# A modulated linear layer and a tanh recurrence on one core: another assignment of features to partitions, low parts of the weights in whole operations, and block 0 in another order

## The chip, the cores and the metric

The kernel runs on one core of a Trainium2 chip. The metric is the device time of one execution in microseconds. The kernel before takes 1168.08 us (median of three runs, 1167.4 to 1169.11). The names of the engines in the profile are PE (TensorE, matrix products), PEld (its weight loads), DVE (VectorE), ACT (ScalarE), POOL (GpSimd) and SP (the engine that issues most of the DMAs; SPq is its queue).

## The reference, cut to what matters

x is (32 sequences, 512 times, 512 features), all weights are 512 x 512.

```python
ys = cond * (1 / sqrt(512))
d = rsqrt(einsum('bi,io->bo', ys * ys, w0 * w0) + 1e-8)
x1 = x + einsum('bsi,io->bso', x * ys[:, None, :], w0) * d[:, None, :]
xw = einsum('btd,dh->bth', x1, Wx) + b
h = cond
for t in range(512):                       # one after the other
    h = tanh(xw[:, t] + h @ Wh)
    out[:, t] = x1[:, t] + h
```

## The kernel before, in words

**Tiles.** Time is cut into 32 blocks of 16 steps. A block of x is 512 columns (16 times by 32 sequences) in four chunks of 128 features, which lie on the partitions. x comes from memory with sequences on partitions (x_rows, four quarters of 32 partitions, one for each quarter of the features) and is turned by VectorE's 32 x 32 transposes (turn_in, line 697, two times of all chunks in each). The output is turned back in the same way (turn_out, line 734). With the features of a quarter q in x_rows as (c f), feature 128 q + 32 c + f lies on partition 32 q + f in chunk c; the rows and columns of the weights are permuted to match (load_weight, raw_chunks, part_chunks).

**Precision.** Each product is made of three fp16 products: high by high, low by high and high by low. A high part is a scaled copy rounded to fp16 (ScalarE); a low part is the scaled value minus the high part. For w0 the low part is taken by 16 operations of 128 columns on VectorE (w0_low, line 518). For Wx and Wh ScalarE first writes a scaled fp32 copy (lines 948 and 952), and VectorE subtracts the high part from it (lines 525 and 530).

**Stages.** Blocks -2 and -1 of the program are the setup: scales, layer 0 (x by w0) and layer 1 (x1 by Wx) of block 0. Then block i runs the recurrence of its 16 steps. In a step TensorE does 32 small products (lines 1206 and 1225), VectorE adds xw twice (pre_high line 751, pre_cross line 759), ScalarE does tanh (lines 890 and 891), and VectorE forms h's low part (h_low, line 768). Between the recurrence's products TensorE does the large ones (128 x 512) of layer 0 and layer 1 of block i + 1, six in a step, and the other engines do what they need for them: scale_out (zd, line 708), x1_sum, x1_high and x1_low, xw_out (line 884), scale_in, xs_high and xs_low for block i + 2, the bound on |x| (x_abs_sum line 860, bound) for block i + 3.

**Order.** Every engine runs its own list in order and waits on semaphores. Which operation stands in which step is set by hand, in tables that map a step to operations ("early" is ahead of h_low on VectorE, "late" behind it). Block 0 has tables of its own (FIRST_...), since its predecessor is the setup: in steps 0 to 2 TensorE has no large products in the kernel before, and in steps 3 to 8 second_layer0 gives it eight each. In the last block, where there is no next block, keep_clock puts four products of no use into each step. SP issues the loads and stores in one queue: block_body stores the second half of block i - 1, stores the first half of block i (both wait for turn_out), then loads block i + 4 (line 273), which waits until the buffer of block i + 2 is turned and summed.

## Time and profile before

| | value |
|---|---|
| median of three runs | 1168.08 us |
| profiled execution, its own time | 1172.24 us |
| its span | 1169.8 us |
| busy share PE, DVE, ACT, POOL | 98%, 88%, 65%, 51% |
| chain of waits: PE, DVE, ACT, DMA | 92%, 3%, 2%, 1% |
| granted clock, mean | 0.993 |

The busy share is that of the span. The chain of waits is followed back from the last instruction to what released it. The setup ends and the recurrence's first addition starts at 46.34 us of the span; block 1's starts at 89.57 us. A granted clock of 1.00 is the level of 2.4 GHz, one of 0.50 that of 1.2 GHz.

### The profile page before, as it was taken

The page shows a single profiled execution, that of the slowest core. Times are in us where ns is not written, and L with a number is a line of the kernel's source. Part 1 is how long each engine was busy: PE and PEld are TensorE (multiplying, and loading weights), DVE is VectorE, ACT ScalarE, POOL GpSimd, SP SyncE. Part 2 cuts the span into 40 slices and gives each one's busy share as a digit, 9 for nine tenths or more (in the row PEclk, how much of TensorE's full clock was granted, in tenths as well). Part 3 has the DMA queues.
Part 4 walks back from the last instruction along what each step waited for, and adds up shares of the span by engine and source line. Part 5 has one row for each costly group of instructions (what it writes and reads, how often), then busy time and mean ns, then how long its engine had stood idle before and what let it go on. Part 6 is the DMA issues. An engine that isn't in the chain of part 4 may idle for free.

```text
span 1169.8 us, 48615 instructions
## 1 busy us (share of the span) xinstructions
PE 1147.8 (98%) x19664; PEld 763.6 (65%) x19664; DVE 1030.6 (88%) x4443; ACT 755.3 (65%) x2861; POOL 598.3 (51%) x502
## 2 busy tenths in 40 slices
PE   8799999999999999999999999999999999999997
PEld 5456666666666666666666666666666666666664
DVE  7887999998989998989889889999898999898877
ACT  6875666666666666666666666666666666665542
POOL 0365555565555565554555655555655555555320
PEclk9899999999999999999999999999999999999999
DMA  9212333231233231233232233323123323211111
GB/s 207 49 23 54 74 75 66 64 72 39 58 75 75 57 74 42 53 75 75 64 67 49 51 69 75 74 57 74 41 55 74 74 57 74 58 37 39 39 32 44
DMA packets 140192, 73.45 MB, mean 63 GB/s; under 512 B 7232, under 2 KB 138432, under 8 KB 139968
## 3 DMA queue, kind: packets, MB, share of 16 engines
q1 hardware_dynamic: 139040, 70.22, 27.3%
q8 instruction: 154, 2.52, 0.9%
q14 instruction: 70, 0.57, 0.2%
q10 hardware_dynamic: 928, 0.13, 0.1%
HBM read 36.77 MB, written 33.55 MB: 60 GB/s over the span
## 4 chain that ended last, share of the span: by engine, by line
PE 92%; DVE 3%; ACT 2%; DMA 1%; SPq 1%; issue 1%; POOL 0%; DVEq 0%; ACTq 0%; POOLq 0%
PE rec_ps L1225 20%; PE mm_ps L1076 18%; PE mm_ps L1077 18%; PE mm_ps L1078 18%; PE rec_ps L1206 17%; DMA x_rows<-in_x_dram 1%; DVE pre_hi L751 1%; PE mm_ps L1152 0%; ACT h_parts L890 0%; DVE pre L759 0%; SPq L280 0%; ACT abs_out L860 0%; DVE zd L708 0%; ACT xw L884 0%; SPq L289 0%
## 5 line engine op out<-in xcount | busy, mean ns | idle before, releaser
L890 ACT ACTIVATE h_parts<-pre 128x64 f16<-128x64 f32 x1024 | 254.9, 249 | 390.6 <-DVE pre L759 386.6
L1206 PEld LDWEIGHTS rec_ps<-h_parts,wh_lo 128*128 128x128 f16 x8192 | 279.1, 96 | 134.3 <-ACT h_parts L890 23.3
L751 DVE SCALAR_TENSOR_TENSOR pre_hi<-rec_ps,downs,xw 128x64 f32<-128x64 f32 x1022 | 243.3, 280 | 93.3 <-PE rec_ps L1225 76.5
L1225 PE MATMUL rec_ps<-h_parts,wh_hi 128*128 128x64 f16 x8192 | 322.4, 193 | 0.6 <-issue 0.6
L1206 PE MATMUL rec_ps<-h_parts,wh_lo 128*128 128x32 f16 x8192 | 287.1, 176 | 6.9 <-ACT h_parts L890 5.8
L1225 PEld LDWEIGHTS rec_ps<-h_parts,wh_hi 128*128 128x128 f16 x8192 | 271.4, 98 | 0.7 <-issue 0.7
L768 DVE TENSOR_TENSOR h_parts<-h_ps,h_parts 128x64 f16<-128x64 f32 x1022 | 219.8, 217 | 32.8 <-ACT h_ps L891 8.7
L759 DVE SCALAR_TENSOR_TENSOR pre<-rec_ps,downs,pre_hi 128x64 f32<-128x64 f32 x1022 | 238.8, 276 | 0.0
L335 POOL TENSOR_TENSOR xs<-x_t,ys_unit 128x512 f32<-128x512 f32 x120 | 152.6, 1272 | 150.5 <-ACT x_t L871 150.5
L341 POOL TENSOR_TENSOR xs_lo<-xs,xs_hi 128x512 f16<-128x512 f32 x124 | 143.4, 1159 | 151.4 <-ACT xs_hi L850 151.4
L891 ACT ACTIVATE h_ps<-pre 128x64 f32<-128x64 f32 x1024 | 213.1, 208 | 0.0
L354 POOL TENSOR_TENSOR x_lo<-x,x_hi 128x512 f16<-128x512 f32 x124 | 143.7, 1159 | 128.7 <-ACT x_hi L878 128.7
L1076 PE MATMUL mm_ps<-x_hi,wx_lo 128*128 128x512 f16 x496 | 188.1, 379 | 1.3 <-POOL x_lo L354 1.3
L1078 PE MATMUL mm_ps<-x_lo,wx_hi 128*128 128x512 f16 x496 | 187.9, 379 | 0.0
L1077 PE MATMUL mm_ps<-x_hi,wx_hi 128*128 128x512 f16 x496 | 187.9, 379 | 0.0
L349 POOL TENSOR_TENSOR x<-zd,x_t 128x512 f32<-128x512 f32 x124 | 158.2, 1276 | 48.1 <-DVE zd L708 48.1
L1076 PE MATMUL mm_ps<-xs_hi,w_lo 128*128 128x512 f16 x480 | 182.7, 381 | 0.0
L1077 PE MATMUL mm_ps<-xs_hi,w_hi 128*128 128x512 f16 x480 | 182.3, 380 | 0.0
L1078 PE MATMUL mm_ps<-xs_lo,w_hi 128*128 128x512 f16 x480 | 182.2, 380 | 0.0
L715 DVE SCALAR_TENSOR_TENSOR y_t<-x,x_down,h_ps 128x256 f32<-128x256 f32 (+1 forms) x257 | 121.0, 471 | 0.0
L734 DVE STREAM_TRANSPOSE y_rows<-y_t 128x256 f32<-128x256 f32 x254 | 110.5, 435 | 0.0
L697 DVE STREAM_TRANSPOSE x_t<-x_rows 128x256 f32<-128x256 f32 x256 | 110.2, 434 | 0.2 <-DMA x_rows<-in_x_dram 0.2
(128 smaller groups left out, 1056.6 us busy)
## 6 DMA issues: line engine op xcount, KB each, us to landing
out_dram<-y_rows SPq DMA_DIRECT2D x252, 128.0 KB, 2.4
x_rows<-in_x_dram SPq DMA_DIRECT2D x124, 256.0 KB, 5.5
x_rows<-in_x_dram SPq DMA_DIRECT2D x8, 128.0 KB, 4.0
w_raw<-in_L_cond_weight_dram SPq DMA_DIRECT2D x8, 128.0 KB, 4.6
wx_raw<-in_L_cond_Wx_dram SPq DMA_DIRECT2D x4, 256.0 KB, 6.7
wh_raw<-in_L_cond_Wh_dram SPq DMA_DIRECT2D x4, 256.0 KB, 9.5
out_dram<-y_rows SPq DMA_DIRECT2D x4, 64.0 KB, 1.8
out_dram<-y_rows SPq DMA_DIRECT2D x6, 32.0 KB, 1.6
```

The source lines that it names most:

```text
L335: g.tensor_tensor(xs[:, grp], x_t[:, par, :, grp * GROUP:(grp + 1) * GROUP, :], ys_over_time, ALU.mult).then_inc(xs_ready, 1)
L349: g.tensor_tensor(x1[:, par, m, :], zd[:, m % 2, :], x_t[:, par, m].rearrange("p t b -> p (t b)"), ALU.add).then_inc(x1_ready, 1)
L751: v.scalar_tensor_tensor(out=pre_hi[:, HALVES[half]], in0=rec_ps[half][:, :, 0, 0:B], scalar=first_down[:] if i_is(n, 0) else wh_down, in1 ...
L759: v.scalar_tensor_tensor(out=pre[:, HALVES[half]], in0=rec_ps[half][:, :, 1, 0:B], scalar=first_down[:] if i_is(n, 0) else wh_down, in1=pr ...
L768: v.tensor_tensor(h_parts[:, HALVES[half], 1, :], h_ps[:, HALVES[half], s % (2 * GROUP), :], h_parts[:, HALVES[half], 0, :], ALU.subtract) ...
L890: a.activation(h_parts[:, HALVES[half], 0, :], pre[:, HALVES[half]], ACT.Tanh).then_inc(h_hi_ready[half], 1)
L891: a.activation(h_ps[:, HALVES[half], s % (2 * GROUP), :], pre[:, HALVES[half]], ACT.Tanh).then_inc(h_ready[half], 1)
L1076: mm(mm_ps[m][:], w_l[:, k, cols(m)], v_h[:, k, :], start=(k == 0), stop=False)
L1077: mm(mm_ps[m][:], w_h[:, k, cols(m)], v_h[:, k, :], start=False, stop=False)
L1078: return mm(mm_ps[m][:], w_h[:, k, cols(m)], v_l[:, k, :], start=False, stop=(k == FC - 1))
L1206: mm(rec_ps[half][:, m % 2, 1, 0:B], wh_lo[:, k, cols(m)], h_parts[:, k, 0, :], start=(m % 2 == 0 and k == 0), stop=False, skip_group_chec ...
L1225: last = mm(rec_ps[half][:, m % 2, :, 0:B], wh_hi[:, k, cols(m)], h_parts[:, k, :, :], start=False, stop=(m % 2 == 1 and k == FC - 1), ski ...
```

## The change

**Features.** In a quarter the features in x_rows are now read as (f c): feature 128 q + 4 f + c lies on partition 32 q + f in chunk c. The transposes read x_rows, and write y_rows, with a stride of four fp32 values. The weights' rows are loaded in runs of four (8 KB for a partition of Wx and Wh), and their columns are read with a stride of four.

**Low parts.** With that stride a low part of 512 columns is one operation on VectorE with three-dimensional operands, straight from the raw weight (low_part), for all three weights. The eight scaled copies on ScalarE are gone.

**Order.** The setup's lists on VectorE, ScalarE and TensorE, block 0's tables, GpSimd's list of block 0 and the place of the load in SP's queue are changed. keep_clock reads wx_hi instead of xs_hi and also stands in steps 0 to 2 of block 0. The diff is cut to its core; of block 0's tables a few lines stand for all. Where a table gave one pair for a step it may now give several.

```diff
@@ -86,11 +86,11 @@
         def raw_chunks(w, k):
-            return w[:, k, :].rearrange("p (q m f) -> p m q f", q=NQ, m=FC)
+            return w[:, k, :].rearrange("p (n m) -> p m n", m=FC)
         def part_chunks(w, k):
-            return w[:, k, :].rearrange("p (m q f) -> p m q f", q=NQ, m=FC)
+            return w[:, k, :].rearrange("p (m n) -> p m n", m=FC)
...
@@ -98,7 +98,7 @@
-        x_rows = sb("x_rows", [P, 2, STEPS, FC, SQ])
+        x_rows = sb("x_rows", [P, 2, STEPS, SQ, FC])
         x_t = sb("x_t", [P, 2, FC, STEPS, B])
         xs = sb("xs", [P, NG, FC, GROUP, B])
         xs_hi, xs_lo = (sb(n, [P, FC, COLS], FP16) for n in ("xs_hi", "xs_lo"))
...
@@ tables of block 0 (step: operations), a few lines @@
-        FIRST_SCALE_OUT_EARLY_AT = {6: ((0, 0),), 8: ((1, 1),), 9: ((2, 0),), 10: ((3, 1),)}
-        FIRST_SCALE_OUT_LATE_AT = {6: ((0, 1),), 7: ((1, 0),), 9: ((2, 1), (3, 0))}
-        FIRST_TURN_IN_EARLY_AT = {0: ((1, 1, 1),), 1: ((1, 3, 0),), 2: ((2, 0, 1),), 3: ((2, 2, 0),), 4: ((2, 2, 1),),
-                                  7: ((2, 3, 0),), 13: ((3, 0, 0),), 15: ((3, 2, 0),)}
+        FIRST_SCALE_OUT_EARLY_AT = {6: ((0, 1),), 7: ((1, 1),), 8: ((2, 1),), 9: ((3, 1),)}
+        FIRST_SCALE_OUT_LATE_AT = {5: ((0, 0),), 6: ((1, 0),), 7: ((2, 0),), 8: ((3, 0),)}
+        FIRST_TURN_IN_EARLY_AT = {0: ((1, 2, 0),), 1: ((1, 3, 1),), 2: ((2, 1, 0),), 3: ((2, 2, 1),), 4: ((2, 3, 0),),
+                                  5: ((2, 3, 1),), 15: ((3, 2, 0),)}
...
@@ -260,7 +261,7 @@
                 return slice(q * SQ, (q + 1) * SQ)
             def load_weight(w_raw, w, loaded):
-                rows = w.rearrange("(q c f) n -> q f c n", q=NQ, c=FC)
+                rows = w.rearrange("(q f c) n -> q f c n", q=NQ, c=FC)
                 for q in range(NQ):
                     sp.dma_start(w_raw[quarter(q)], rows[q]).then_inc(loaded, 16)
...
@@ -303,9 +304,9 @@
             def block_body(i, load_next):
                 if not i_is(i, 0):
                     store(i - 1, 1)
-                store(i, 0)
                 if load_next:
                     load(i + 4)
+                store(i, 0)
             for n in range(1, STAGES):
...
@@ -375,17 +376,16 @@
                     return
                 if i_is(i, 0):
                     x1_sum(1, 0, 1)
+                    scale_in(2, 0, 0)
+                    x1_sum(1, 1, 1)
                     x1_low(1, 0, 1)
-                    x1_sum(1, 1, 1)
+                    x1_sum(1, 2, 1)
                     x1_low(1, 1, 1)
-                    scale_in(2, 0, 0)
-                    x1_sum(1, 2, 1)
                     x1_sum(1, 3, 1)
                     x1_low(1, 2, 1)
-                    scale_in(2, 1, 0)
                     x1_low(1, 3, 1)
-                    scale_in(2, 2, 0)
-                    scale_in(2, 3, 0)
+                    for grp in range(1, NG):
+                        scale_in(2, grp, 0)
                     for grp in range(NG):
                         xs_low(2, grp)
                     return
...
@@ -509,25 +509,20 @@
                 dve.wait_ge(xs_hi_ready, grp + 1)
                 v.tensor_tensor(xs_lo[:, :, cols], xs_columns(grp), xs_hi[:, :, cols], ALU.subtract).then_inc(xs_lo_ready, 1)
+            def low_part(w, w_raw, w_hi, w_lo, k, hi_ready, ready):
+
+                dve.wait_ge(hi_ready, k + 1)
+                v.scalar_tensor_tensor(out=part_chunks(w_lo, k), in0=raw_chunks(w_raw, k), scalar=ups[:, w:w + 1],
+                                       in1=part_chunks(w_hi, k), op0=ALU.mult, op1=ALU.subtract).then_inc(ready, 1)
+
             def w0_low(k):
-
-
-                dve.wait_ge(w0_hi_ready, k + 1)
-                for m in range(FC):
-                    part, rows = slice(m * P, (m + 1) * P), w0_raw[:, k, :].rearrange("p (q m f) -> p m q f", q=NQ, m=FC)
-                    v.scalar_tensor_tensor(out=w0_lo[:, k, part].rearrange("p (q f) -> p q f", q=NQ), in0=rows[:, m],
-                                           scalar=w0_up, in1=w0_hi[:, k, part].rearrange("p (q f) -> p q f", q=NQ),
-                                           op0=ALU.mult, op1=ALU.subtract).then_inc(w0_ready, 1)
+                low_part(W0, w0_raw, w0_hi, w0_lo, k, w0_hi_ready, w0_ready)
             def wx_low(k):
-                dve.wait_ge(wx_hi_ready, k + 1)
-                dve.wait_ge(wx_scaled_ready, k + 1)
-                v.tensor_tensor(wx_lo[:, k, :], wx_scaled[:, k, :], wx_hi[:, k, :], ALU.subtract).then_inc(wx_ready, 1)
+                low_part(WX, wx_raw, wx_hi, wx_lo, k, wx_hi_ready, wx_ready)
             def wh_low(k):
-                dve.wait_ge(wh_hi_ready, k + 1)
-                dve.wait_ge(wh_scaled_ready, k + 1)
-                v.tensor_tensor(wh_lo[:, k, :], wh_scaled[:, k, :], wh_hi[:, k, :], ALU.subtract).then_inc(wh_ready, 1)
+                low_part(WH, wh_raw, wh_hi, wh_lo, k, wh_hi_ready, wh_ready)
             def x1_sum(m):
...
@@ -623,24 +618,25 @@
                 xs_low(2)
                 xs_low(3)
                 dve.wait_ge(scale_part[W0], UP_PART)
+                w0_low(0)
                 d_step(0)
-                w0_low(0)
+                w0_low(1)
+                d_step(1)
                 scale_step(WX, 0)
-                d_step(1)
-                w0_low(1)
+                w0_low(2)
+                d_step(2)
                 scale_step(WX, 1)
-                d_step(2)
-                w0_low(2)
+                w0_low(3)
+                d_step(3)
                 scale_step(WX, 2)
-                d_step(3)
-                w0_low(3)
+                bound(0, 6)
                 d_step(4)
-                bound(0, 6)
+                scale_step(WX, 3)
                 d_step(5)
-                scale_step(WX, 3)
+                scale_step(WX, 4)
                 d_step(6)
-                for k in range(4, 7):
-                    scale_step(WX, k)
+                scale_step(WX, 5)
+                scale_step(WX, 6)
                 bound(0, 7)
                 dve.wait_ge(d_part, 7)
...
@@ -695,7 +691,7 @@
                         dve.wait_ge(x1_ready, (n - 1) * FC)
                 ts = slice(grp * GROUP + half * GROUP // 2, grp * GROUP + (half + 1) * GROUP // 2)
                 v.transpose(x_t[:, n % 2, :, ts, :].rearrange("p c t b -> p t c b"),
-                            x_rows[:, n % 2, ts]).then_inc(x_turned, 1)
+                            x_rows[:, n % 2, ts].rearrange("p t f c -> p t c f")).then_inc(x_turned, 1)
             def scale_out(n, m, half):
...
@@ -944,14 +938,6 @@
                         a.activation(part_chunks(wh_hi, k), raw_chunks(wh_raw, k), ACT.Copy,
                                      scale=wh_up).then_inc(wh_hi_ready, 1)
-                    def wx_scale(k):
-                        a.activation(part_chunks(wx_scaled, k), raw_chunks(wx_raw, k), ACT.Copy,
-                                     scale=wx_up).then_inc(wx_scaled_ready, 1)
-
-                    def wh_scale(k):
-                        a.activation(part_chunks(wh_scaled, k), raw_chunks(wh_raw, k), ACT.Copy,
-                                     scale=wh_up).then_inc(wh_scaled_ready, 1)
-
                     act.wait_ge(wx_in, NQ * 16)
                     for k in range(FC):
                         w_abs_sum(WX, wx_raw, wx_lo, k)
@@ -960,25 +946,22 @@
                         w_abs_sum(WH, wh_raw, wh_lo, k)
                     act.wait_ge(bias_in, NQ * 16)
                     a.activation(table_warm[:], bias_t[:], ACT.Tanh)
+                    x_abs_sum(1, 0)
                     act.wait_ge(scale_part[WX], UP_PART)
                     wx_high(0)
                     wx_high(1)
+                    x_abs_sum(1, 1)
                     x1_high(0, 0, 0)
                     wx_high(2)
                     wx_high(3)
                     x1_high(0, 1, 0)
-                    x_abs_sum(1, 0)
+                    x_abs_sum(1, 2)
                     x1_high(0, 2, 0)
-                    x_abs_sum(1, 1)
+                    x_abs_sum(1, 3)
                     x1_high(0, 3, 0)
-                    x_abs_sum(1, 2)
-                    x_abs_sum(1, 3)
-                    for k in range(FC):
-                        wx_scale(k)
                     act.wait_ge(scale_part[WH], UP_PART)
                     for k in range(FC):
                         wh_high(k)
-                        wh_scale(k)
                     for m in range(FC):
                         xw_out(0, m, 0)
                     x_abs_sum(2, 0)
...
@@ -1034,7 +1017,7 @@
                 for k in range(FC):
-                    mm(mm_ps[k][:], w0_hi[:, k, 0:P], xs_hi[:, k, :], start=True, stop=True)
+                    mm(mm_ps[k][:], w0_hi[:, k, 0:P], wx_hi[:, k, :], start=True, stop=True)
             def variance_part(k):
...
@@ -1092,13 +1075,12 @@
                 for m in range(FC):
                     for k in range(FC):
                         mm(mm_ps[m][:], w0_hi[:, k, cols(m)], xs_lo[:, k, :], start=False, stop=False)
+                setup_max_sum(WX)
                 for m in range(FC):
                     for k in range(FC):
-                        pe.wait_ge(w0_ready, FC * (k + 1))
+                        pe.wait_ge(w0_ready, k + 1)
                         last = mm(mm_ps[m][:], w0_lo[:, k, cols(m)], xs_hi[:, k, :], start=False, stop=(k == FC - 1))
                     last.then_inc(z_done, 1)
-                    if m == 0:
-                        setup_max_sum(WX)
             def first_layer1():
...
@@ -1249,7 +1231,13 @@
                 for s in range(STEPS):
                     if rec:
                         step(i, s)
+                    if s in bound_sum_at and i + bound_sum_at[s] < NBLK:
+                        bound_sum(i + bound_sum_at[s])
                     if i_is(i, 0):
+                        if s < 3:
+                            if s == 0:
+                                pe.wait_ge(xw_ready, FC)
+                            keep_clock()
                         second_layer0(s)
                     elif prod and s < STEPS // 2:
                         for m, k in LAYER0_ORDER[2 * s:2 * s + 2]:
@@ -1258,8 +1246,6 @@
                         if s == 0:
                             pe.wait_ge(xw_ready, NBLK * FC)
                         keep_clock()
-                    if s in bound_sum_at and i + bound_sum_at[s] < NBLK:
-                        bound_sum(i + bound_sum_at[s])
                     if prod:
                         for m, k in layer1_at.get(s, ()):
```

VectorE, the end of layer 0's setup, before (w_lo is w0's low part, d_inv, d_var and d_t the demodulation factor, quad_in, maxima and exps the scale of Wx):

```order
L549 RECIPROCAL d_inv<-d_root 128x128
L518 SCALAR_TENSOR_TENSOR w_lo<-w_raw,ups,w_hi 128x128 x4
L449 TENSOR_REDUCE quad_in_wx<-w_abs 128x1
L551 TENSOR_TENSOR d_var<-d_var,d_inv 128x128
L518 SCALAR_TENSOR_TENSOR w_lo<-w_raw,ups,w_hi 128x128 x4
L451 STREAM_TRANSPOSE quad_out_wx<-quad_in_wx 128x32
L551 TENSOR_TENSOR d_var<-d_var,d_inv 128x128
L518 SCALAR_TENSOR_TENSOR w_lo<-w_raw,ups,w_hi 128x128 x4
L453 TENSOR_REDUCE maxima<-quad_out_wx 128x1
L553 TENSOR_SCALAR d_var<-d_var 128x128
L518 SCALAR_TENSOR_TENSOR w_lo<-w_raw,ups,w_hi 128x128 x4
```

The same place in the changed kernel:

```order
L515 SCALAR_TENSOR_TENSOR w_lo<-w_raw,ups,w_hi 128x512
L544 RECIPROCAL d_inv<-d_root 128x128
L515 SCALAR_TENSOR_TENSOR w_lo<-w_raw,ups,w_hi 128x512
L546 TENSOR_TENSOR d_var<-d_var,d_inv 128x128
L449 TENSOR_REDUCE quad_in_wx<-w_abs 128x1
L515 SCALAR_TENSOR_TENSOR w_lo<-w_raw,ups,w_hi 128x512
L546 TENSOR_TENSOR d_var<-d_var,d_inv 128x128
L451 STREAM_TRANSPOSE quad_out_wx<-quad_in_wx 128x32
L515 SCALAR_TENSOR_TENSOR w_lo<-w_raw,ups,w_hi 128x512
L548 TENSOR_SCALAR d_var<-d_var 128x128
L453 TENSOR_REDUCE maxima<-quad_out_wx 128x1
```

Sixteen operations became four, and the first stands ahead of the reciprocal.

TensorE, from the last product of the setup (L1128) into block 0's step 3, before (rec_ps is the recurrence, mm_ps the large products):

```order
L1128 MATMUL mm_ps<-x_hi,wx_lo 128x512 x16
L1206 MATMUL rec_ps<-h_parts,wh_lo 128x32 x16
L1225 MATMUL rec_ps<-h_parts,wh_hi 128x2x32 x16
L1206 MATMUL rec_ps<-h_parts,wh_lo 128x32 x16
L1225 MATMUL rec_ps<-h_parts,wh_hi 128x2x32 x16
L1206 MATMUL rec_ps<-h_parts,wh_lo 128x32 x16
L1225 MATMUL rec_ps<-h_parts,wh_hi 128x2x32 x16
L1206 MATMUL rec_ps<-h_parts,wh_lo 128x32 x16
L1225 MATMUL rec_ps<-h_parts,wh_hi 128x2x32 x16
L1152 MATMUL mm_ps<-xs_hi,w_hi 128x512 x8
```

The same place in the changed kernel (L1020 is keep_clock):

```order
L1110 MATMUL mm_ps<-x_hi,wx_lo 128x512 x16
L1188 MATMUL rec_ps<-h_parts,wh_lo 128x32 x16
L1207 MATMUL rec_ps<-h_parts,wh_hi 128x2x32 x16
L1020 MATMUL mm_ps<-wx_hi,w_hi 128x512 x4
L1188 MATMUL rec_ps<-h_parts,wh_lo 128x32 x16
L1207 MATMUL rec_ps<-h_parts,wh_hi 128x2x32 x16
L1020 MATMUL mm_ps<-wx_hi,w_hi 128x512 x4
L1188 MATMUL rec_ps<-h_parts,wh_lo 128x32 x16
L1207 MATMUL rec_ps<-h_parts,wh_hi 128x2x32 x16
L1020 MATMUL mm_ps<-wx_hi,w_hi 128x512 x4
L1188 MATMUL rec_ps<-h_parts,wh_lo 128x32 x16
L1207 MATMUL rec_ps<-h_parts,wh_hi 128x2x32 x16
```

Four large products stand behind the recurrence's in each of the steps 0 to 2.

SP's queue, before (the loads of blocks 1 to 3 are the x12; each load of a block is four DMAs, each store of half a block four):

```order
L273 DMA x_rows<-in_x_dram 32x16x128 x12
L280 DMA out_dram<-y_rows 32x8x128 x4
L273 DMA x_rows<-in_x_dram 32x16x128 x4
L280 DMA out_dram<-y_rows 32x8x128 x8
L273 DMA x_rows<-in_x_dram 32x16x128 x4
```

And in the changed kernel:

```order
L274 DMA x_rows<-in_x_dram 32x16x128 x16
L281 DMA out_dram<-y_rows 32x8x128 x8
L274 DMA x_rows<-in_x_dram 32x16x128 x4
L281 DMA out_dram<-y_rows 32x8x128 x8
L274 DMA x_rows<-in_x_dram 32x16x128 x4
```

The load of block 4 moved ahead of the first store, and each later load ahead of the store of its block's first half.

## Rows read from the trace of the kernel before

**Rows 1.** Windows over the engines: start:end, length, busy us (instructions), PE clock, DMA share, GB/s.

```profile
46.34:53.53 7.19, 4.46 (x97) 4.14 (x98) 6.75 (x28) 5.83 (x22) 5.47 (x6) 0.56 0.16 40
53.53:57.95 4.42, 4.42 (x45) 2.21 (x43) 1.96 (x8) 2.07 (x9) 2.99 (x3) 0.56 0.84 177
57.95:89.57 31.62, 30.18 (x479) 18.87 (x476) 25.75 (x118) 22.00 (x75) 19.04 (x16) 1.00 0.14 31
89.57:127.89 38.32, 36.27 (x610) 23.88 (x609) 31.34 (x138) 22.94 (x88) 19.29 (x16) 0.96 0.36 74
135.00:169.60 34.60, 34.60 (x611) 23.25 (x609) 31.19 (x137) 22.92 (x88) 19.24 (x17) 1.00 0.29 63
```

**Rows 2.** The timeline of the DMA queue of SP: start us, us, then the instruction.

```profile
84.94 2.06 SPq L273 DMA_DIRECT2D x_rows<-in_x_dram  x4
...
152.59 2.78 SPq L273 DMA_DIRECT2D x_rows<-in_x_dram  x4
...
187.23 2.45 SPq L273 DMA_DIRECT2D x_rows<-in_x_dram  x4
```

**Rows 3.** The timeline of the setup, all engines (in brackets: idle before, releaser).

```profile
24.42 1.13 DVE L518 SCALAR_TENSOR_TENSOR w_lo<-w_raw,ups,w_hi 128x128 f16<-128x128 f32 x4
...
26.89 0.39 PE L1098 MATMUL mm_ps<-xs_hi,w_lo 128*128 128x512 f16 x1 [0.83 <-DVE w_lo L518]
...
28.10 1.33 ACT L940 ACTIVATE wx_hi<-wx_raw,ups 128x512 f16<-128x512 f32 x2 [1.37 <-DVE ups L461]
...
28.50 0.76 DVE L708 TENSOR_TENSOR zd<-mm_ps,zd_factor 128x256 f32<-128x256 f32 x2
...
34.44 0.63 ACT L878 ACTIVATE x_hi<-x 128x512 f16<-128x512 f32 x1 [0.21 <-DVE x L534]
...
36.20 2.55 ACT L948 ACTIVATE x<-wx_raw,ups 128x512 f32<-128x512 f32 x4
...
37.19 0.65 DVE L540 TENSOR_TENSOR x_lo<-x,x_hi 128x512 f16<-128x512 f32 x1
...
39.71 1.29 DVE L525 TENSOR_TENSOR wx_lo<-x,wx_hi 128x512 f16<-128x512 f32 x2
...
43.07 1.38 DVE L530 TENSOR_TENSOR wh_lo<-xw,wh_hi 128x512 f16<-128x512 f32 x2
43.55 2.76 ACT L884 ACTIVATE xw<-mm_ps,bias_t,xw_down 128x512 f32<-128x512 f32 x4
...
46.34 0.48 DVE L751 SCALAR_TENSOR_TENSOR pre_hi<-rec_ps,first_down,xw 128x64 f32<-128x64 f32 x2 [0.89 <-ACT xw L884]
```

**Rows 4.** Groups by line and shape, VectorE: busy us, mean ns; idle before.

```profile
L697 DVE STREAM_TRANSPOSE x_t<-x_rows 128x256 f32<-128x256 f32 x256 | 110.2, 434 | 0.2 <-DMA x_rows<-in_x_dram 0.2
...
L534 DVE SCALAR_TENSOR_TENSOR x<-x_t,x_up,zd 128x512 f32<-128x512 f32 x4 | 3.0, 752 | 0.0
...
L576 DVE STREAM_TRANSPOSE cond_t<-cond_rows 128x128 f32<-128x128 f32 x1 | 0.3, 311 | 5.1 <-DMA cond_rows<-in_cond_dram 5.1
```

**Rows 5.** TensorE in the timeline of block 0, two neighbouring steps.

```profile
62.22 0.55 PE L1206 MATMUL rec_ps<-h_parts,wh_lo 128*128 128x32 f16 x16
...
64.81 0.55 PE L1206 MATMUL rec_ps<-h_parts,wh_lo 128*128 128x32 f16 x16
```

**Rows 6.** The timeline where TensorE or ScalarE stood still, blocks 0 and 1.

```profile
72.94 0.38 PE L1076 MATMUL mm_ps<-x_hi,wx_lo 128*128 128x512 f16 x1 [1.27 <-POOL x_lo L354]
...
76.73 0.66 PE L1206 MATMUL rec_ps<-h_parts,wh_lo 128*128 128x32 f16 x16 [0.17 <-ACT h_parts L890]
...
94.12 0.63 ACT L860 ACTIVATE abs_out<-x_rows 128x512 bf16<-128x512 f32 x1 [2.56 <-DMA x_rows<-in_x_dram]
...
95.04 0.69 PE L1206 MATMUL rec_ps<-h_parts,wh_lo 128*128 128x32 f16 x16 [2.05 <-ACT h_parts L890]
```

**Rows 7.** The timeline of the last block, two neighbouring steps of VectorE.

```profile
1162.23 0.48 DVE L751 SCALAR_TENSOR_TENSOR pre_hi<-rec_ps,downs,xw 128x64 f32<-128x64 f32 x2
...
1164.30 0.48 DVE L751 SCALAR_TENSOR_TENSOR pre_hi<-rec_ps,downs,xw 128x64 f32<-128x64 f32 x2
```

59 lines of the change are left out of this document (29 added, 30 removed).

## The prediction

> **What bounds the kernel now.** I read the windows over the engines first, block by block. In a block of the middle TensorE is busy for the whole window at a clock of 1.00 [rows 1], and the loads of two neighbouring blocks are issued 34.64 us apart [rows 2], so a step takes 34.64 / 16 = 2.165 us. VectorE is busy for 31.19 of 34.60 us there, which leaves 0.21 us of idle time a step. Blocks 2 to 30 are 29 of this kind, 1005 us, and nothing that takes work off VectorE or ScalarE makes them shorter, since TensorE's products are all kept. What can be won lies where TensorE is not dense: in the setup, up to the first addition of the recurrence at 46.34 us [rows 3]; in block 0, 43.23 us from there to 89.57; and in block 1, 38.32 us, 3.68 more than a block of the middle [rows 1]. What can be lost lies on VectorE, in all blocks.
>
> Then the timeline, at the places where TensorE waits. Block 0 has three kinds of loss. In steps 0 to 3 the granted clock is 0.56 on average, close to the lower level of 1.2 GHz: it fell after TensorE had almost nothing to do between two steps, and step 3 with its eight large products takes 4.42 us [rows 1], against 2.59 us for a step with eight of them at 2.4 GHz [rows 5]. In step 9 TensorE waits 1.27 us for x1's low part on GpSimd, and smaller waits follow [rows 6]. In block 1 ScalarE, in its own order, waits 2.56 us for block 4's x (DMA) ahead of a tanh, so the recurrence stands; TensorE waits 2.05 us and goes on at the lower clock [rows 6]. That load was issued only at 84.94 us, behind the store of block 0's first half [rows 2].
>
> **The change, part by part.** All sums are against the profiled execution (1172.24 us, a span of 1169.8 and 2.4 around it). The median of the three runs, 1168.08 us, is 4.2 us below it; I take the differences in microseconds from the one to the other.
>
> *Block 4's load.* In the changed queue it stands ahead of the first store and waits for the last turn of block 2, now in step 5 of block 0, some 60 us into the span. Its data are wanted at the start of block 1, over 20 us later; before, it landed within 10 us of its issue [rows 2, 6]. So block 1's surplus of 3.68 us goes whole, the stretch at the low clock with it. What is late next there is nothing that I can find: block 1 is then a block of the middle. The later loads were never waited for and are issued seven steps earlier; the store behind a load still waits for a later turn (step 12 or 10) than the load does (step 5 or 3), so no store is held up. Gain 3.7 us (bounds 2.0, the wait alone, and 3.7).
>
> *Steps 0 to 3 of block 0.* keep_clock's four products (a large product takes (2.59 - 2.165) / 2 = 0.21 us, from a step with eight and one with six) fill 0.85 us in which TensorE stands anyway. In the last block, where the same products stand, a step takes 2.07 us [rows 7]. But steps 0 to 2 hold nine transposes, and VectorE is busy for 6.75 of their 7.19 us [rows 1]: so they become 6.75 us, a gain of 0.4. Step 3 goes from 4.42 to 2.6 us, a gain of 1.8. Together 2.2 us (bounds: 0, if the clock still falls, and 2.8, if the three steps go to 2.07 us).
>
> *Steps 4 to 15 of block 0.* At full clock and without a wait these are five steps of 2.59 us with eight large products, five of 2.165 with six, and two of 2.165 + 0.64 with nine: 29.4 us, against 31.62 [rows 1]. The new tables take zd of chunk 0 one step earlier (the late part of step 5) and the last one at step 9; GpSimd's list takes x1_low(0) behind x1_sum(1). Followed with 1.27 us for a sum and 1.16 for a low part, each low part is ready over a microsecond ahead of its first product: that of chunk 1 about 8.9 us after step 6's first addition, its product not before 10.4. Gain 2.2 us (bounds 0.9, if half of the waiting comes back elsewhere, and 2.2).
>
> *The setup.* w0's last four operations of 128 columns take 1.13 us together [rows 3]; an operation of the same kind over 512 contiguous columns takes 0.75 us [rows 4]. With that TensorE's wait of 0.83 us for w0's low part goes, and VectorE's chain of small operations that scales Wx ends earlier: the first zd moves from 28.50 [rows 3] to about 26.8 us. ScalarE follows less, since its own list (the sums of |Wh|, a table load, now the sum of |x| ahead of the wait that idled it 1.37 us at 28.10) fills its time: x1's last high part moves from 34.44 to about 34.2. VectorE's last x1_low moves from 37.19 to 35.4, since it no longer has a sum of |x| to wait for. The four low parts of Wx then end at 39.8 instead of 41.0, those of Wh at 43.5 instead of 44.45 (43.07 + 1.38), each at the price of the 0.75 us operation. ScalarE's eight scaled copies are gone (2.55 us for four [rows 3]), so xw_out, which began at 43.55 behind them and whose end at 46.31 held the first addition for 0.89 us, can follow TensorE's four groups and ends near 43.6. What is late next is Wh's low part and four transposes behind it on VectorE (0.36 us each from start to start): the first addition comes at 44.85 instead of 46.34. Gain 1.5 us (bounds: 0.2, if ScalarE's high part decides all that follows, and 2.8, what xw_out alone would give).
>
> *Transposes with a stride of four.* No row of this kernel reads or writes fp32 with that stride, so the price is bounded by neighbours. From 128 columns (311 ns) to 256 (434 ns) a transpose costs 0.96 ns a column [rows 4], one a cycle. The lower end is no change. The upper end is a second pass for each column, 246 ns more for an operation of 256 columns. I take no change: in the kernel before, the other side of the same transpose already has another order (runs of 32 into four chunks) at the same 434 ns. I hold the upper end as a rival, since it is by far the dearest step: 16 transposes a block.
>
> The Trainium skill speaks against the choice: "SBUF — State Buffer", section "Door 1: The DMA port swizzle", says that SBUF is read in lines of 16 bytes and that two accesses to a line are needed to hide its latency, with a penalty where each access goes to a new one. A stride of four fp32 is one access a line. The same passage names four fp32 as how far one may stride for free. No row here shows which holds; by the first reading the sum is the first rival's.
>
> *The rest.* The weights' rows come in longer runs and the bias in fewer pieces. The only waits for DMA in the setup are about half a microsecond each; I count 0 (bounds 0 and 0.5 gained). bound_sum's place changes only step 5 of block 0, by one product of one column.
>
> *Sum.* 3.7 + 2.2 + 2.2 + 1.5 = 9.6 us. The profiled execution would go to 1162.6 us, the median from 1168.08 to 1158.5 us.
>
> **The rivals.**
>
> *First, slower: the stride costs on VectorE.* The recurrence is a chain through VectorE, so what a step lacks there is lost. The tables put two transposes in four steps of a block and one in eight. At 246 ns more each, the four steps lack 2 x 0.246 - 0.21 = 0.28 us, the eight 0.04 us: 1.4 us a block at least, and up to 3.9 us if nothing is hidden. Near the lower end, 1.6 us by 31 blocks is 50 us, and the setup's low and high parts and block 0's transposes add some 6: about 1215 us. For it: VectorE's 88% busy share, idle 0.21 us a step, and the fact that an early transpose stands directly ahead of h_low. Against it: the transpose's insensitivity to the order on its other side. It decides from the point where it eats 9.6 us, 0.31 us a block: four steps that lack 2x - 0.21 give x = 0.14 us, a transpose of 0.58 us. A transpose of 0.48 us would cost nothing.
>
> *Second: block 0 keeps half its loss.* TensorE stands about 0.9 us between Wx's last product and the recurrence, and if the clock falls there, steps 0 to 3 keep most of their 2.2 us; or a wait for the scaled input comes in place of that for x1. For it: the clock fell in this very stretch before. Against it: keep_clock held it at a full 1.00 in the last block. That costs 2 to 4 us: about 1161.5 us.
>
> *Third: the load does not move in effect.* Then block 1 keeps its 3.7 us: 1162.2 us. It would need block 2's last turn or sum to be late by 20 us; nothing speaks for it.
>
> **How the numbers follow.** Forecast 0.66, first rival 0.13, second 0.18, third 0.03. The likeliest case gives 1158.5 us, its own range 1156.5 to 1160.5. The range for 8 in 10 holds the second and third too and leaves out the first, whose end is unbounded for this purpose: 1154.5 to 1164.5 us. What a measurement of this kernel can tell from no change is about 0.2%, 2.3 us. Faster by more than that: 0.86 (the forecast, the other two but for 0.01). Within it: 0.03 (0.02 of the first rival, for a stride that costs little, and 0.01). Slower: 0.11.
>
> **What would show it.** A transpose of 0.43 us in the groups by line, as before. A block of the middle of 34.64 us. Block 1 as long as block 2, and no wait of ScalarE for x. A clock of 1.00 from the start to block 1, step 3 of block 0 at 2.6 us, no wait for x1's low part. The first addition at 44.85 us, with VectorE's transposes directly ahead of it. The prediction is wrong if a block of the middle grows, above all from a transpose over 0.5 us, or if the clock still reads 0.5 in block 0.

## The result: slower by 7.5 us, where 9.6 us less was forecast

The changed kernel takes 1175.24 us (median of four runs, 1174.35 to 1175.97), the kernel before 1167.74 us beside it (four runs, 1166.21 to 1169.11). The ratio on record is 1.0056 with a 95% interval of 1.003 to 1.0081; here and below such a ratio is the estimate on record and can differ a little from the quotient of the medians, which is 1.0064 here. The forecast was 1158.5 us, and the time lies outside the range too.

The profiled execution of the changed kernel took 1175.23 us; its span is 1173.4 us, TensorE is busy for 98%, VectorE for 93% (88% before), ScalarE for 65%, and the granted clock is 0.997 on average. I cut the span at the starts of pre_hi that open blocks 0, 1, 2 and 3. Windows over the engines (start:end, length, busy us of PE, PEld, DVE, ACT and POOL, PE clock, DMA share, GB/s), the kernel after:

```profile
0.00:53.43 53.43, 40.10 (x250) 21.78 (x250) 42.43 (x117) 39.97 (x71) 1.46 (x7) 0.97 0.59 120
53.43:93.48 40.05, 37.97 (x621) 24.63 (x622) 37.03 (x152) 29.30 (x102) 27.83 (x24) 1.00 0.31 68
93.48:128.21 34.73, 34.73 (x609) 23.24 (x608) 32.93 (x138) 22.92 (x88) 19.27 (x16) 1.00 0.27 63
128.21:162.99 34.78, 34.78 (x610) 23.38 (x609) 32.97 (x137) 22.92 (x88) 19.29 (x16) 1.00 0.28 63
```

Against [rows 1] three things stand out. Block 0 is 3.18 us shorter (40.05 for 43.23) and block 1 is 3.59 us shorter (34.73 for 38.32), both at a full clock. Forecast were 4.4 us for block 0 and 3.7 for block 1, so most of what was to be gained there was gained. The setup is 7.09 us longer (53.43 for 46.34). And a block of the middle is longer by 0.14 us (34.78 for the 34.64 between two loads in [rows 2]), with VectorE busy for 32.97 us in it instead of 31.19. A ledger of all profiled kernels, in microseconds (the rest runs from the start of block 2 to the span's end):

| kernel | first addition | block 0 | block 1 | rest | span |
|---|---|---|---|---|---|
| before | 46.34 | 43.23 | 38.32 | 1041.91 | 1169.8 |
| after | 53.43 | 40.05 | 34.73 | 1045.19 | 1173.4 |
| load moved alone | 46.04 | 43.49 | 34.62 | 1041.75 | 1165.9 |
| after, weights not strided | 47.00 | 40.11 | 34.74 | 1045.25 | 1167.1 |
| after, transposes not strided | 52.72 | 39.33 | 34.64 | 1041.21 | 1167.9 |
| after, nothing strided | 46.50 | 38.55 | 34.64 | 1041.21 | 1160.9 |
| new order on the old layout | 47.05 | 38.60 | 34.63 | 1041.22 | 1161.5 |
| the same without keep_clock in block 0 | 46.28 | 41.15 | 34.64 | 1041.13 | 1163.2 |

Why the setup and the blocks grew stands in the groups by line (VectorE first, then ScalarE), the kernel after:

```profile
L747 DVE SCALAR_TENSOR_TENSOR pre_hi<-rec_ps,downs,xw 128x64 f32<-128x64 f32 x1022 | 243.0, 279 | 51.6 <-PE rec_ps L1207 32.8 <-ACT xw L878 7.6
L764 DVE TENSOR_TENSOR h_parts<-h_ps,h_parts 128x64 f16<-128x64 f32 x1022 | 192.7, 213 | 16.5 <-ACT h_ps L885 5.2
L730 DVE STREAM_TRANSPOSE y_rows<-y_t 128x256 f32<-128x256 f32 x254 | 163.5, 644 | 0.0
L693 DVE STREAM_TRANSPOSE x_t<-x_rows 128x256 f32<-128x256 f32 x256 | 160.9, 632 | 0.0
...
L908 ACT ACTIVATE w_hi<-w_raw,ups 128x512 f16<-128x512 f32 x4 | 4.7, 1210 | 0.0
L934 ACT ACTIVATE wx_hi<-wx_raw,ups 128x512 f16<-128x512 f32 x4 | 4.7, 1221 | 0.0
L938 ACT ACTIVATE wh_hi<-wh_raw,ups 128x512 f16<-128x512 f32 x4 | 4.6, 1216 | 0.1
```

The kernel before:

```profile
L751 DVE SCALAR_TENSOR_TENSOR pre_hi<-rec_ps,downs,xw 128x64 f32<-128x64 f32 x1022 | 243.3, 280 | 93.3 <-PE rec_ps L1225 76.5 <-ACT xw L884 8.0
...
L768 DVE TENSOR_TENSOR h_parts<-h_ps,h_parts 128x64 f16<-128x64 f32 x1022 | 219.8, 217 | 32.8 <-ACT h_ps L891 8.7
...
L914 ACT ACTIVATE w_hi<-w_raw,ups 128x512 f16<-128x512 f32 x4 | 2.7, 710 | 0.0
```

A transpose takes 0.63 to 0.64 us instead of 0.434 [rows 4], whether the stride is on the side it reads or on the side it writes, and a high part of a weight on ScalarE takes 1.21 us instead of 0.71. All transposes together add 103.7 us of busy time (163.5 + 160.9 against 110.5 + 110.2), but the blocks from block 2 on grew by only 3.3 us beside the kernel before. Most of the rest was paid out of waits: the idle time ahead of pre_hi fell by 41.7 us (93.3 to 51.6), that ahead of h_low by 16.3 (32.8 to 16.5), and h_low itself became 27.1 us "cheaper" (219.8 to 192.7), though nothing about it was changed and one of its operations lasts as long as before (217 and 213 ns): the two of a pair overlap more. That last number is the one that my prediction lacked; how it comes about is shown below.

The setup grows at every strided operation in the chain. From its timeline, the kernel after (start us, us, ..., in brackets the idle time before and its releaser):

```profile
29.83 0.76 DVE L704 TENSOR_TENSOR zd<-mm_ps,zd_factor 128x256 f32<-128x256 f32 x2
...
33.24 2.33 ACT L934 ACTIVATE wx_hi<-wx_raw,ups 128x512 f16<-128x512 f32 x2
...
36.23 1.44 PE L1093 MATMUL mm_ps<-x_hi,wx_hi 128*128 128x512 f16 x3 [1.93 <-ACT x_hi L872]
...
37.79 0.16 DVE L456 TENSOR_SCALAR exps<-rec_ps 128x1 int32<-128x1 int32 x1 [2.84 <-PE rec_ps L1043]
...
40.70 0.65 DVE L535 TENSOR_TENSOR x_lo<-x,x_hi 128x512 f16<-128x512 f32 x1
...
44.12 2.14 DVE L515 SCALAR_TENSOR_TENSOR wx_lo<-wx_raw,ups,wx_hi 128x512 f16<-128x512 f32 x2
...
49.23 2.13 DVE L515 SCALAR_TENSOR_TENSOR wh_lo<-wh_raw,ups,wh_hi 128x512 f16<-128x512 f32 x2
...
51.29 2.21 DVE L693 STREAM_TRANSPOSE x_t<-x_rows 128x256 f32<-128x256 f32 x4
51.42 0.56 PE L1188 MATMUL rec_ps<-h_parts,wh_lo 128*128 128x32 f16 x16 [2.12 <-DVE wh_lo L515]
```

I compare with the same program without any stride, an experiment below. The first zd is already late by 3.4 us (29.83 for 26.46), behind the strided high and low parts of w0. Then ScalarE's second pair of high parts of Wx (33.24, 2.33 us) stands ahead of the next x_hi. TensorE waits 1.93 us for that, and what stands behind TensorE's wait in its queue is the small product with which the maximum of Wh is summed, so VectorE waits 2.84 us too. That wait is not itself the loss, for without strides it is there as well (3.11 us, ended at 34.69 instead of 37.79); the place where it ends is 3.1 us later. From there VectorE is the chain. The last x_lo starts at 40.70, in the same program without strides at 37.60 (3.1 us earlier); the second pair of wx_lo at 44.12 for 40.24 (3.9); the last pair of wh_lo at 49.23 for 43.84 (5.4); the four transposes at 51.29 for 45.16 (6.1); pre_hi at 53.43 for 46.50 (6.9).

### The profile page after: what moved, and what is told of

Its sections match the earlier page's. It is cut to its first block, busy times and chain, and to the rows that moved or that the text cites. A ratio compares the mean times of both kernels' runs of the same rounds, so it can differ in the third digit from the quotient of the medians.

```text
span 1173.4 us, 48612 instructions
## 1 busy us (share of the span) xinstructions
PE 1151.3 (98%) x19676; PEld 766.3 (65%) x19676; DVE 1090.8 (93%) x4431; ACT 757.6 (65%) x2853; POOL 598.2 (51%) x502
## 3 DMA queue, kind: packets, MB, share of 16 engines
q1 hardware_dynamic: 138016, 70.22, 26.8%
## 4 chain that ended last, share of the span: by engine, by line
PE 93%; DVE 3%; ACT 3%; SPq 0%; DMA 0%; issue 0%; DVEq 0%; ACTq 0%
PE rec_ps L1207 21%; PE mm_ps L1059 18%; PE mm_ps L1061 18%; PE mm_ps L1060 18%; PE rec_ps L1188 17%; DVE pre_hi L747 1%; DVE x_t L693 0%; DMA w_raw<-in_L_cond_weight_dram 0%; ACT w_hi L908 0%; ACT wx_hi L934 0%; DVE pre L755 0%; DVE wx_lo L515 0%; DVE wh_lo L515 0%; ACT h_parts L884 0%; ACT x L905 0%
## 5 line engine op out<-in xcount | busy, mean ns | idle before, releaser
L747 DVE SCALAR_TENSOR_TENSOR pre_hi<-rec_ps,downs,xw 128x64 f32<-128x64 f32 x1022 | 243.0, 279 | 51.6 <-PE rec_ps L1207 32.8
L764 DVE TENSOR_TENSOR h_parts<-h_ps,h_parts 128x64 f16<-128x64 f32 x1022 | 192.7, 213 | 16.5 <-ACT h_ps L885 5.2
L350 POOL TENSOR_TENSOR x<-zd,x_t 128x512 f32<-128x512 f32 x124 | 158.3, 1277 | 45.5 <-DVE zd L704 45.5
L730 DVE STREAM_TRANSPOSE y_rows<-y_t 128x256 f32<-128x256 f32 x254 | 163.5, 644 | 0.0
L693 DVE STREAM_TRANSPOSE x_t<-x_rows 128x256 f32<-128x256 f32 x256 | 160.9, 632 | 0.0
```

Of the source, the lines that this page charges most:

```text
L693: v.transpose(x_t[:, n % 2, :, ts, :].rearrange("p c t b -> p t c b"), x_rows[:, n % 2, ts].rearrange("p t f c -> p t c f")).then_inc(x_tu ...
L730: v.transpose(y_rows[:, at:at + GROUP // 2].rearrange("p t f c -> p t c f"), y_t[:, grp % 2, :, ts].rearrange("p c t b -> p t c b")).then_ ...
L747: v.scalar_tensor_tensor(out=pre_hi[:, HALVES[half]], in0=rec_ps[half][:, :, 0, 0:B], scalar=first_down[:] if i_is(n, 0) else wh_down, in1 ...
L764: v.tensor_tensor(h_parts[:, HALVES[half], 1, :], h_ps[:, HALVES[half], s % (2 * GROUP), :], h_parts[:, HALVES[half], 0, :], ALU.subtract) ...
```

## The experiments

My theory after the result was that one property, fp32 read or written with a stride of four, costs on both engines and explains all of the loss, while the new order does what was forecast. The rivals were that the new setup's order or block 0's tables lose, or that TensorE's weights or the DMAs suffer from the layout.

The sets of runs come from several chips. The kernel before has medians of 1167.74, 1167.97, 1168.31 and 1169.2 us in them, so a difference of medians from two sets can be off by about 1 us; the ledger of the profiled executions is the finer measure of where time went.

**The new order alone.** The old layout and the old setup (with one more transpose at its end, which the new tables want); block 0's tables, GpSimd's list, the load's place and keep_clock as in the kernel after.

```diff
-                store(i, 0)
                 if load_next:
                     load(i + 4)
+                store(i, 0)
@@ block 0's tables, an example
-        FIRST_SCALE_OUT_LATE_AT = {6: ((0, 1),), 7: ((1, 0),), 9: ((2, 1), (3, 0))}
+        FIRST_SCALE_OUT_LATE_AT = {5: ((0, 0),), 6: ((1, 0),), 7: ((2, 0),), 8: ((3, 0),)}
```

> The kernel before, with all that the change moves from block 0 on (block 0's tables, keep_clock in steps 0 to 2, GpSimd's list, the load ahead of the store, the second turn of block 1's group 1 in the setup), but with the old assignment of features and the old setup. Theory A (the stride is the whole loss, the order is a gain): setup about 0.4 us longer than before (one more transpose, first addition at 46.7), block 0 about 39.5 us instead of 43.2, block 1 34.7, later blocks 34.64: 3.5 to 7 us faster than before, about 1161 to 1164 us. Theory B (the new order only pays in the profiled run, since the stall in block 1 comes and goes): 3 us faster at most, block 1's part being nothing against the median of before. Theory C (the new order itself costs, the stride nothing much): no faster than before.

Measured: 1162.63 us (four runs, 1162.58 to 1163.33) beside 1169.2 (24 runs) for the kernel before, a ratio of 0.9939 (0.9922 to 0.9955). It beats both kernels. Windows of its blocks 0 and 1, the kernel with the new order alone:

```profile
47.05:85.65 38.60, 38.21 (x623) 24.53 (x624) 33.86 (x152) 29.87 (x104) 27.59 (x24) 1.00 0.31 71
85.65:120.28 34.63, 34.63 (x610) 23.25 (x609) 31.21 (x137) 22.91 (x88) 19.27 (x16) 1.00 0.28 63
```

TensorE is busy for 38.21 of block 0's 38.60 us (in steps 0 to 2 a part of that is keep_clock's products): little is left to win there by order. Block 0 is 4.63 us shorter than before; steps 0 to 3 and 4 to 15 were forecast to give 4.4. Cut at step 4's first addition (56.04 us), steps 0 to 3 take 8.99 us instead of 11.61 and steps 4 to 15 29.61 instead of 31.62. The old layout with the new order is the better kernel, and what was lost lies in the layout or the setup.

**The load alone.** The kernel before with the move of the load in that diff and nothing else.

> The kernel before with one edit: the load of block i + 4 ahead of the store of block i's first half. Theory A: the 3.7 us of block 1 go in every run: 1164 us. Theory B (the profiled run of before was an unlucky one, its own time being 4.2 us above the median): same as before within 0.7 us, 1167 to 1168 us.

Measured: 1166.75 us (nine runs, 1165.84 to 1167.8), ratio 0.9973 (0.9963 to 0.9983). In the profiled execution block 1 went from 38.32 to 34.62 us, all of the surplus. The medians differ by 2.45 us only. The kernel before spreads over 4.7 us in its 24 runs (1167.2 to 1171.94), this one over 2.0 in its nine. So the gain is nearer to the 1167 to 1168 us of theory B than to the 1164 of theory A. This would fit a wait for the load that differs from execution to execution in the kernel before and was long in the profiled one, 4.2 us above the median; with a single profile of that kernel it is not shown.

**The strides taken away, one at a time and together.** From the kernel after. The transposes read and write contiguous runs, or the weights' columns are taken in contiguous runs, or both; the features then no longer match, which the expectations say.

```diff
@@ transposes (x_rows; y_rows in the same way)
-                            x_rows[:, n % 2, ts].rearrange("p t f c -> p t c f"))
+                            x_rows[:, n % 2, ts].rearrange("p t f c -> p t (f c)").rearrange("p t (c f) -> p t c f", c=FC))
@@ weights
-            return w[:, k, :].rearrange("p (n m) -> p m n", m=FC)
+            return w[:, k, :].rearrange("p (m n) -> p m n", m=FC)
```

> The changed kernel with only the transposes' access of x_rows and y_rows contiguous again (features are then permuted against the weights, so this leaves the mapping of features out; all operations are the same in kind, number and shape). Theory A: transposes 0.43 us instead of 0.63 to 0.64, blocks from the second on 34.64 us instead of 34.76, block 0 shorter by 1 to 2 us (its steps 0 to 2 are bound by VectorE at 2.62 us), the setup shorter by 0.8 (four transposes ahead of the first addition): 5 to 7 us less than the changed kernel, 1168.5 to 1170 us. Rival: stride-four transposes are hidden behind TensorE and only the weights' operations cost: 1 to 2 us less.

Measured: 1168.91 us (ten runs, 1168.55 to 1169.68), 6.3 us under the kernel after. The rest from block 2 on is 1041.21 us, 3.98 less than with strides, or 0.13 us for each of 30 blocks. Block 0 is 0.72 us shorter and the setup 0.71. That makes 5.5 us between the two profiles; the profiled execution of this kernel was the slowest of its ten, 0.8 us over the median.

> The changed kernel with only the reads of the raw weights contiguous (the weights' columns are then permuted; operations the same in number and shape). Theory A: w_hi 0.71 instead of 1.21 us, low parts 0.75 instead of 1.12, first addition at about 45.5 us instead of 53.4: 7 to 8 us less than the changed kernel, 1167 to 1168.5 us. Rival (the setup's length comes from its new order, not from the stride): less than 3 us gained.

Measured: 1168.81 us (ten runs, 1168.03 to 1170.4), 6.4 us under the kernel after. All of it is the setup, 47.00 for 53.43, and the blocks stay as they were. Expected were 7 to 8 us and a first addition at 45.5.

> The changed kernel with both accesses contiguous, that of the transposes and that of the raw weights (features are then permuted against each other, so the mapping of features is left out; operations the same in kind, number and shape). If the two costs of the stride add up (6.3 us from the transposes, 6.4 from the weights): first addition at 46.3 us or earlier, block 0 39.3 us, later blocks 34.64, about 1162.5 us. If the setup's new order is a gain of 1.5 us by itself, as was predicted, the first addition is at 44.9 us and the time 1161 us. Rival (the two overlap, DVE being late anyway): 1165 us or more.

Measured: 1162.74 us (four runs, 1162.08 to 1163.14), ratio to the kernel before 0.9953 (0.9937 to 0.997). That is 12.5 us under the kernel after; the two single ones add to 12.8. Its rest is 1041.21, the same as with the new order on the old layout. The loads and the places of the weights in memory are still those of the kernel after, so the rival that the DMAs or TensorE's weights suffer from the layout falls with this run. Its first addition comes at 46.50 us, at 46.34 in the kernel before: whole operations for the low parts, no scaled copies and the setup's new order give nothing even without the stride. Its timeline:

```profile
26.46 0.76 DVE L704 TENSOR_TENSOR zd<-mm_ps,zd_factor 128x256 f32<-128x256 f32 x2
...
28.16 0.63 ACT L854 ACTIVATE abs_out<-x_rows 128x512 bf16<-128x512 f32 x1 [1.71 <-DMA x_rows<-in_x_dram]
...
34.69 0.16 DVE L456 TENSOR_SCALAR exps<-rec_ps 128x1 int32<-128x1 int32 x1 [3.11 <-PE rec_ps L1043]
...
43.84 1.41 DVE L515 SCALAR_TENSOR_TENSOR wh_lo<-wh_raw,ups,wh_hi 128x512 f16<-128x512 f32 x2
45.16 1.42 DVE L693 STREAM_TRANSPOSE x_t<-x_rows 128x256 f32<-128x256 f32 x4
45.30 0.57 PE L1188 MATMUL rec_ps<-h_parts,wh_lo 128*128 128x32 f16 x16 [0.54 <-DVE wh_lo L515]
...
46.50 0.44 DVE L747 SCALAR_TENSOR_TENSOR pre_hi<-rec_ps,first_down,xw 128x64 f32<-128x64 f32 x2
```

The last low part of Wh ends at 45.25, at 44.45 in the kernel before [rows 3]. I had it at 43.5. The first zd comes at 26.46 us, as forecast (26.8). But ScalarE's list now has a sum of |x| of block 1 ahead of the high parts of Wx, and there it waits 1.71 us for that block's x: the high parts start at 28.79 us, at 28.10 in the kernel before [rows 3], though their scale was ready at 26.04 us. From 28.16 on ScalarE's list is dense up to x1's third high part, TensorE's sum of Wh's maximum comes late behind it, and VectorE waits 3.11 us for that sum. x1's last high part comes at 35.53 us (34.2 forecast) and the last x1_low at 37.60 (35.4 forecast). From 38 us on VectorE is dense, and each low part is now 0.71 us, where the subtraction from the scaled copy took 0.65 (1.29 us for two, [rows 3]), some 0.5 us for eight. The wait is as long as what is missing (46.50 less 1.71 is 44.79, and 44.85 was forecast), but no run takes it away by itself, so that it is the cause is argued and not shown. In the kernel after, the strided high parts of w0 make ScalarE late enough for the wait to be gone; where the weights alone have no stride it is 0.87 us.

**keep_clock.** The new order alone, without the four products in steps 0 to 2 of block 0.

```diff
-                        if s < 3:
-                            if s == 0:
-                                pe.wait_ge(xw_ready, FC)
-                            keep_clock()
```

> The kernel of e6_order_only (old features and setup, new order from block 0 on) without keep_clock in steps 0 to 2 of block 0. Theory A (the lower clock in steps 0 to 3 costs about 2 us): granted clock 0.5 again in steps 1 to 3, step 3 4.4 us instead of 2.4, 2 to 2.5 us slower than e6_order_only, about 1165 us. Rival (the new tables alone remove the loss, the clock follows): no slower than e6_order_only, 1162.6 us.

Measured: 1164.79 us (eight runs, 1164.13 to 1165.22), 2.2 us over the one with them, and 1.8 over that one's second set of runs (below). Windows of steps 0, 1 and 3, without the products:

```profile
46.28:48.66 2.38, 1.37 (x32) 1.37 (x32) 2.23 (x9) 2.26 (x9) 1.78 (x3) 0.67 0.00 0
48.66:51.06 2.40, 1.54 (x36) 1.38 (x33) 2.25 (x9) 1.82 (x8) 2.02 (x2) 0.50 0.00 1
...
53.46:57.86 4.40, 4.40 (x45) 2.19 (x43) 1.97 (x8) 2.07 (x9) 2.24 (x3) 0.56 0.76 140
```

and with them:

```profile
47.05:49.20 2.15, 2.12 (x37) 1.35 (x38) 2.08 (x9) 2.03 (x8) 1.56 (x3) 1.00 0.00 0
49.20:51.40 2.20, 2.02 (x38) 1.24 (x36) 2.13 (x10) 1.85 (x8) 2.05 (x2) 1.00 0.00 0
...
53.60:56.04 2.44, 2.44 (x41) 1.60 (x40) 1.94 (x9) 2.09 (x9) 2.44 (x3) 1.00 1.03 232
```

TensorE is at 1.2 GHz (0.50) after a step in which it was busy for 1.37 of 2.38 us, and at 2.4 GHz throughout in the kernel where it was busy for 2.12 of 2.15 and 2.02 of 2.20 us. Most of the gain is in step 3 (4.40 to 2.44 us), as forecast.

**What a stride costs, by itself.** A small kernel, executed once, that times one operation of each kind, three times, at strides of 1, 2, 3, 4 and 8 fp32.

```diff
+            for s in (1, 2, 3, 4, 8):
+                v.transpose(read[s][:, r], src[s][:, 0:256, 0])
+                v.transpose(write[s][:, r, :, 0], src[1][:, 0:256, 0])
+                v.scalar_tensor_tensor(out=low[s][:, r], in0=src[s][:, :, 0], scalar=scale[:], in1=high[:], ...)
+                a.activation(act_out[s][:, r], src[s][:, :, 0], ACT.Copy, scale=scale[:])
```

> Transposes of 128x256 fp32 that read (read_) or write (write_) with a stride of 1, 2, 3, 4 and 8 values, fp32 to fp16 scalar_tensor_tensor of 512 columns (low_) and ScalarE's copy with scale of 512 columns (act_) that read with those strides, three of each, nothing else running (only a corner of the output is written, the reference's work is left out). Theory A (one access a 16-byte line costs a second cycle): strides 1 to 2 cost nothing, 3 little, 4 and 8 as much as the changed kernel shows: 0.63 us a transpose, 1.1 a low part, 1.2 on ScalarE. Rival (the cost grows with the stride): 8 clearly dearer than 4, 2 between 1 and 4.

Groups by line and shape, the small kernel (VectorE, then ScalarE):

```profile
L57 DVE SCALAR_TENSOR_TENSOR low_four<-src_four,scale,high 128x512 f16<-128x512 f32 x3 | 3.1, 1069 | 0.0
...
L57 DVE SCALAR_TENSOR_TENSOR low_one<-src_one,scale,high 128x512 f16<-128x512 f32 x3 | 2.0, 732 | 0.0
...
L53 DVE STREAM_TRANSPOSE read_four<-src_four 128x256 f32<-128x256 f32 x3 | 1.6, 593 | 0.0
...
L53 DVE STREAM_TRANSPOSE read_three<-src_three 128x256 f32<-128x256 f32 x3 | 1.3, 483 | 0.0
...
L53 DVE STREAM_TRANSPOSE read_one<-src_one 128x256 f32<-128x256 f32 x3 | 1.1, 416 | 0.0
L53 DVE STREAM_TRANSPOSE read_two<-src_two 128x256 f32<-128x256 f32 x3 | 1.1, 413 | 0.0
...
L69 ACT ACTIVATE act_four<-src_four,scale 128x512 f16<-128x512 f32 x3 | 3.3, 1178 | 0.0
...
L69 ACT ACTIVATE act_one<-src_one,scale 128x512 f16<-128x512 f32 x3 | 1.9, 711 | 0.0
```

All of it in one table (mean ns):

| stride in fp32 | 1 | 2 | 3 | 4 | 8 |
|---|---|---|---|---|---|
| transpose 128x256, read | 416 | 413 | 483 | 593 | 596 |
| transpose 128x256, written | 403 | 402 | 460 | 589 | 596 |
| low part 128x512, VectorE | 732 | 731 | 856 | 1069 | 1087 |
| copy with a scale 128x512, ScalarE | 711 | 730 | 951 | 1178 | 1193 |

The price begins above a stride of two, is whole at four (16 bytes) and hardly grows to eight. That agrees with the reading of the Trainium skill, "SBUF — State Buffer", section "Door 1: The DMA port swizzle", by which two accesses have to fall into each line of 16 bytes, and speaks against the same passage's four fp32 as a free stride.

**How much a step hides.** My formula gave a step 0.21 us on VectorE for both of its transposes, but the blocks grew by 0.13 us and not by 0.7 or more. The timeline of VectorE shows a second place. The kernel before:

```profile
602.65 0.48 DVE L751 SCALAR_TENSOR_TENSOR pre_hi<-rec_ps,downs,xw 128x64 f32<-128x64 f32 x2 [0.19 <-PE rec_ps L1225]
...
603.42 0.44 DVE L697 STREAM_TRANSPOSE x_t<-x_rows 128x256 f32<-128x256 f32 x1
603.78 0.49 DVE L768 TENSOR_TENSOR h_parts<-h_ps,h_parts 128x64 f16<-128x64 f32 x2
```

and the kernel after:

```profile
603.27 0.33 DVE L764 TENSOR_TENSOR h_parts<-h_ps,h_parts 128x64 f16<-128x64 f32 x2
603.53 0.64 DVE L693 STREAM_TRANSPOSE x_t<-x_rows 128x256 f32<-128x256 f32 x1
604.13 0.48 DVE L747 SCALAR_TENSOR_TENSOR pre_hi<-rec_ps,downs,xw 128x64 f32<-128x64 f32 x2
...
604.91 0.63 DVE L693 STREAM_TRANSPOSE x_t<-x_rows 128x256 f32<-128x256 f32 x1
605.47 0.31 DVE L764 TENSOR_TENSOR h_parts<-h_ps,h_parts 128x64 f16<-128x64 f32 x2
```

An early transpose now takes 0.56 us from start to start (604.91 to 605.47) instead of 0.36 (603.42 to 603.78), but the pair of h_low behind it takes 0.31 instead of 0.49. Before, the second of the pair waited for ScalarE's second half of h (it ends at 604.01 us, the second starts at 604.04) and the two started 0.26 us apart; now both find their operands ready and start 0.10 us apart, overlapping. A late transpose is paid from the idle time ahead of pre_hi, 0.19 us before and none at 604.13. By this one place a step would hide up to 0.37 us, 0.18 and 0.19. Two kernels test that: the new order on the old layout, with one more transpose of 128 x 128, or of 128 x 32, behind each of the blocks from 2 on.

```diff
                 v.transpose(x_t[:, n % 2, :, ts, :].rearrange("p c t b -> p t c b"),
                             x_rows[:, n % 2, ts]).then_inc(x_turned, 1)
+                v.transpose(spare[:, len(turned_again) % 8], ys_unit[:, :4])       # or [:, :1]
```

> The new order on the old layout, and behind each 128 x 256 transpose of the blocks from 2 on (16 a block) one more transpose of 128 x 128 into a buffer that nobody reads. It takes 0.31 us, and about 0.24 us from start to start. Theory: a step of the middle hides about 0.36 us on VectorE, 0.21 as idle time and 0.15 inside the busy time of h_low, whose second operation waits in it. Then the four steps with two transposes a block grow by 0.48 - 0.36 = 0.12 us each and the others not at all: about 0.5 us a block, 14 us in all, near 1177 us. Rival (the formula of the prediction, slack 0.21 us): 4 x 0.27 + 8 x 0.03 = 1.3 us a block, 39 us in all, near 1202 us. Second rival: all of it is lost, 16 x 0.24 = 3.8 us a block, about 1278 us.

> The same with one more transpose of 128 x 32 (0.20 us, about 0.13 from start to start) behind each. Theory (slack 0.36 us a step): two of them are 0.26 us, so nothing grows: 1162.6 to 1164 us. Rival (slack 0.21): 4 x 0.05 = 0.2 us a block, 6 us in all, near 1169 us. If each costs its 0.13 us wherever it stands: 2.1 us a block, 1225 us. With a stride of four a transpose grew by 0.20 us and a block by 0.12, which by the theory is 4 x (0.40 - 0.36) = 0.16.

Measured: 1171.06 us (eight runs) with the large one and 1162.89 us (two runs) with the small one, beside 1162.98 us (five runs on the same chip) with none. The timeline, the kernel with the transposes of 128 x 128:

```profile
603.51 0.43 DVE L701 STREAM_TRANSPOSE x_t<-x_rows 128x256 f32<-128x256 f32 x1
603.87 0.27 DVE L707 STREAM_TRANSPOSE spare<-ys_unit 128x128 f32<-128x128 f32 x1
604.07 0.11 DVE L490 TENSOR_SCALAR x_up<-x_exp 128x1 int32<-128x1 int32 x1
604.10 0.34 DVE L779 TENSOR_TENSOR h_parts<-h_ps,h_parts 128x64 f16<-128x64 f32 x2
```

The large one takes 0.20 us from start to start (603.87 to 604.07), not the 0.24 that I had written, the small one 0.09. Twice 0.09 us a step is hidden altogether, as it would be with 0.21 us of slack too, so the small one does not decide. Twice 0.20 us costs 8.1 us, 0.27 us for each of 30 blocks; with 0.20 the formula with 0.21 us gives 4 x 0.19 = 0.76, and with 0.36 us 4 x 0.04 = 0.16. Neither is exact. Both take it that the four steps with two transposes (1, 10, 13 and 14) are the ones that grow, and the trace says otherwise. From one step's first pre_hi to the next one's, mean over blocks 2 to 29, in microseconds (the steps that are left out are the same in all three within 0.005):

| step | transposes in it | new order alone | kernel after | one more of 128 x 128 behind each |
|---|---|---|---|---|
| 0 | 1 | 2.072 | 2.138 | 2.132 |
| 1 | 2 | 2.162 | 2.162 | 2.162 |
| 10 | 2 | 2.162 | 2.162 | 2.226 |
| 12 | 1 | 2.162 | 2.197 | 2.196 |
| 13 | 2 | 2.162 | 2.192 | 2.201 |
| 14 | 2 | 2.162 | 2.162 | 2.234 |
| 15 | 1 | 2.283 | 2.283 | 2.294 |
| block | 16 | 34.64 | 34.78 | 34.92 |

With the stride the growth lies in steps 0, 12 and 13; steps 1, 10 and 14 hide twice 0.20 us in full. With the extra transposes steps 10 and 14 grow too. So what is hidden differs from step to step, and one figure for all, 0.21 or 0.37, is the wrong picture. Why steps 0 and 12 grow with one transpose, and why the same 0.20 us costs twice as much in a block when it is an operation of its own, stays open.

**Scaled copies on GpSimd.** If VectorE's own chain holds the setup, would the old form of the low parts with the copies on GpSimd be better than ScalarE?

```diff
-                    for k in range(FC):
-                        wx_scale(k)
@@ GpSimd, ahead of its first sums; Wh in the same way
+                    for k in range(FC):
+                        g.tensor_scalar(part_chunks(wx_scaled, k), raw_chunks(wx_raw, k), wx_up, None, ALU.mult)
```

> The kernel of e6_order_only with the eight scaled copies of Wx and Wh made by GpSimd, which does nothing in the setup, instead of ScalarE. Theory A (in the old setup ScalarE's list sets the first addition, by xw_out behind the copies): xw_out follows TensorE and ends near 45.2 us, first addition 0.8 to 1.1 us earlier than in e6_order_only, 1161.6 us. Rival (VectorE's low parts of Wh set it, or a copy on GpSimd takes over 1.5 us or slows VectorE): no gain.

Measured: 1162.5 us (four runs, 1162.04 to 1163.02). Its first addition came at 45.92 us in the profile, 1.13 earlier than with the copies on ScalarE, but the two had run on different chips. So both ran once more on one chip:

> The new order from block 0 on with the old layout and the old setup, to stand beside the next one on one chip: 1162.6 us, the first addition at 47.05 us.

> The same with the eight scaled copies of Wx and Wh on GpSimd, on the same chip. In one profile each the first addition came 1.13 us earlier and the span was 1.3 us shorter, while the medians of two different chips differed by 0.1 us. Theory: the gain is real, 1161.4 us. Rival: GpSimd's late copies give it back or it was chance, 1162.6 us.

Measured: 1162.98 us (five runs, 1162.46 to 1163.11) with the copies on ScalarE and 1162.57 (five runs, 1162.26 to 1163.06) with them on GpSimd; the first additions came at 46.57 and 46.55 us. The 1.13 us were the spread of the setup between executions: the same program had it at 47.05 and 46.57, and the one with the copies on GpSimd at 45.92 and 46.55. A gain of 0.4 us may be there and can't be told by ranges that overlap; the 1161.4 us of the theory are not reached.

## Why the prediction was wrong, step by step

- **Transposes with a stride of four: the step that failed in the reasoning.** "I take no change", because the other side of the same transpose already had another order at 434 ns. That other order is in runs of 32 contiguous values, and the small kernel shows that contiguous and strided by two are alike (416 and 413 ns) while four costs 593. It was no evidence for a stride of four. Measured: 0.20 us more for each, of the 0.246 of the upper end.
- **The first rival, slower: right in kind, wrong in size.** It named the stride on VectorE and gave 1215 us. The blocks lost 4 us from block 2 on, not 50, for the formula counted idle time alone, 0.21 us in every step. The pairs of h_low give way too, and steps 1, 10 and 14 hide twice 0.20 us in full. Its lower end, 1.4 us a block, still lay ten times over the 0.13 measured. Its deciding point, a transpose of 0.58 us, is wrong for the same reason.
- **The setup: the step that was missed most.** Forecast -1.5 us, measured +7.1. 6.4 us are the stride on the weights' reads (low parts 1.12 us instead of the 0.75 on which I reckoned, high parts 1.21 instead of 0.71). ScalarE's high parts did not enter my sum, though the same function gives the columns to both engines. The remaining +0.7 are the four transposes ahead of the first addition. Without any stride the setup gains nothing: the first addition comes at 46.50 us, and 44.85 was forecast. There "the only waits for DMA in the setup are about half a microsecond each" failed: the sum of |x| that was moved ahead of Wx's high parts, to fill an idle time of ScalarE, waits 1.71 us for block 1's x.
- **Block 4's load: right.** Forecast -3.7, block 1 -3.59 (-3.70 with the load alone), with ScalarE's wait of 2.56 us gone and the clock at 1.00. By the medians the load alone is worth 2.45 us.
- **Steps 0 to 3: right with the order alone.** Forecast -2.2; with the order alone they lost 2.62 (11.61 to 8.99 us), and the products are worth 1.8 to 2.2 us by the medians and 2.55 in block 0. In the kernel after, VectorE's strided transposes make steps 0 to 2 2.62 us each, where 6.75 us were forecast for the three.
- **Steps 4 to 15: right in the order alone.** Forecast -2.2, measured -2.01 (31.62 to 29.61); together with steps 0 to 3 forecast -4.4, measured -4.63. In the kernel after it is -3.18, since the strided operations take some of it back.
- **From the profiled execution to the median: missed.** I took the profile's microseconds over to the median. With the order alone the span lost 8.3 us (8.1 forecast by these three terms), and the median 6.6 beside one set of runs and 5.3 beside another. A load's wait that is longer in the profiled execution than in most would explain it, but no second profile of the kernel before shows that.

The sum as it came out: the new order and setup without strides -5.2 us by the medians (1162.74 beside 1167.97), the strides +12.5, together 7.3, and the result +7.5.

## What to carry to other kernels

A layout that makes an access regular can still make it dear: before fp32 is read or written with a stride, time one operation of each engine at that stride, and count every operation that uses the same view, also those on the other engine. When a layout and an order are changed together, run each alone; here the order by itself beats both kernels. Ask of slack where it lies and not only how much there is: a pair of operations whose second one waits overlaps less, and that is slack which idle time doesn't show. An operation that is moved to fill an idle time brings its own wait with it.

## What the runs showed of the hardware that I had not expected

- fp32 at a stride of two costs nothing on VectorE and 19 ns of 711 on ScalarE; at four it costs 43% on a transpose (416 to 593 ns), 46% on a low part (732 to 1069) and 66% on ScalarE's copy (711 to 1178); at eight hardly more (596, 1087 and 1193). A stride on the written side of a transpose costs about the same (403 to 589).
- VectorE's busy time grows when an operation has to wait for its operands: the pair of h_low took 0.49 us where the second one waited and they started 0.26 us apart, and 0.31 us where it did not and they started 0.10 us apart, with 217 and 213 ns for one of them.
- With a load that is waited for the time spreads more: the kernel before lies within 4.7 us in 24 runs, the one with the load moved within 2.0 in nine. That the wait is what varies is not shown.
